# Attention cores: masks added to the bias on GpSimd, high parts of the queries made on ScalarE

**Profiler page.** How to read it: one execution, slowest core, us unless ns; L and a number is a source line. 1 busy time by engine, 2 the same in 40 slices (tenths; PEclk the granted TensorE clock), 3 DMA queues, 4 the chain that set the end, 5 groups by cost and what they waited for, 6 DMA issues and landing times. The chain is left out here.

```text
span 3379.3 us, 59080 instructions
## 1 busy us (share of the span) xinstructions
PE 2571.7 (76%) x16218; PEld 2001.7 (59%) x16219; DVE 1609.9 (48%) x4408; ACT 1408.5 (42%) x3317; POOL 778.7 (23%) x1016
## 2 busy tenths in 40 slices
PE   5799999982973642794469999998599998172596
PEld 2467777772873541463236677777577777162585
DVE  3477766641113134122676776664588883224011
ACT  2466667731221321231336666774254542043121
POOL 0122232212013034003122223231233320304001
PEclk9999999995987866897789999999899999595798
DMA  3022221102851746212002212220200000282785
GB/s 105 32 81 68 73 78 64 56 15 76 317 120 41 236 140 248 86 56 70 26 4 81 83 58 85 68 73 14 72 1 1 0 0 10 94 264 66 272 318 184
DMA packets 146045, 315.58 MB, mean 93 GB/s; under 512 B 22006, under 2 KB 97142, under 8 KB 139488
## 3 DMA queue, kind: packets, MB, share of 16 engines
q1 hardware_dynamic: 133600, 281.91, 24.9%
q0 software_dynamic: 12288, 31.83, 3.3%
HBM read 270.25 MB, written 53.55 MB: 96 GB/s over the span
## 5 line engine op out<-in xcount | busy, mean ns | idle before, releaser
L748 DVE CUSTOM_DVE_ANT_0 prob_l<-ps_s,bias_l,nsn 128x1024 f32<-128x1024 f32 (+3 forms) x256 | 277.1, 1082 | 184.0 <-DVEq L747 181.9
L681 PE MATMUL ps_s<-khi,stage 128*128 128x512 f32 (+5 forms) x768 | 341.9, 445 | 0.0
L948 POOL DMA_INDIRECT yg<-slot_outputs,slot x128 | 129.4, 1011 | 867.2 <-PEq L87 460.4
L812 ACT ACTIVATE prob_l<-prob_l,nmax 128x1024 f32<-128x1024 f32 (+3 forms) x256 | 252.2, 985 | 66.2 <-DVE nmax L748 63.0
L681 PE MATMUL ps_s<-klo,stage 128*128 128x512 f32 (+5 forms) x768 | 264.0, 344 | 0.0
L675 PE MATMUL ps_s<-km,ident 128*128 128x384 bf16 (+5 forms) x704 | 217.2, 308 | 10.6 <-POOL stage L655 10.0
L714 PE MATMUL ps_o<-pT_l,v 128*64 128x256 f32 x1664 | 207.8, 387 | 0.0
L646 POOL COPY nsn<-nsn 128x4 f32 (+1 forms) x128 | 24.1, 188 | 783.1 <-DVE diff L765 649.8
L1490 ACT ACTIVATE hT<-ps_h,ws 128x128 f32<-128x128 f32 x320 | 91.4, 369 | 264.3 <-PE ps_h L1463 264.3
L655 POOL TENSOR_TENSOR stage<-qo,stage 64x256 fp32r<-64x256 f32 x256 | 188.2, 735 | 47.3 <-POOLq L654 47.3
L804 ACT ACTIVATE pT_l<-ps_pt 128x512 f32<-128x512 f32 x256 | 152.9, 597 | 99.4 <-PE ps_pt L689 96.2
(11 more groups left out here) (323 smaller groups left out, 6043.3 us busy)
## 6 DMA issues: line engine op xcount, KB each, us to landing
ws<-in_L_ffn_experts_dram SPq DMA_DIRECT2D x40, 2052.0 KB, 7.5
ws<-in_L_cond_experts_dram SPq DMA_DIRECT2D x80, 384.0 KB, 4.3
xs<-slot_rows SPq DMA_DIRECT2D x160, 128.0 KB, 3.4
slot_outputs<-ys SPq DMA_DIRECT2D x160, 128.0 KB, 3.8
bias_l<-in_fside_16xSxS_dram SPq DMA_DIRECT2D x16, 512.0 KB, 3.5
mlp_w<-in_L_ffn_experts_dram SPq DMA_DIRECT2D x8, 1024.0 KB, 14.4
bias_by_partition<-bias_table SPq DMA_DIRECT2D x1, 8192.0 KB, 33.6
bias_l<-bias_by_partition SPq DMA_DIRECT2D x16, 512.0 KB, 3.5
```

What stands on the lines that cost most here:

```text
L681: ins = pe.matmul(ps_s[:, u, at:at + hi - lo], stage[:, x.s, x.h % 2, x.h // 2, :], att[part][:, b * S + lo:b * S + hi], start=False, stop ...
L748: dve.tensor_tensor_reduce(out=spans(x, prob), in0=scored(x), in1=spans(x, bias), scale=-1.0, scalar=nsn[:, s, h:h + 1], op0=ALU.add, op1= ...
L812: act.activation(prob[x.s][:, x.h, 0:x.W], prob[x.s][:, x.h, 0:x.W], ACT.Exp, bias=nmax[:, x.s, x.h:x.h + 1], scale=-1.0, accum_out=rsum[: ...
L948: gp.indirect_dma_start(out=yg[:, k, t, :], out_offset=None, in_=self.ys_dram[0:self.n_slots, :], in_offset=bass.IndirectOffsetOnAxis(ap=s ...
```

**Old kernel.**

- median of 3 runs: 3378.38 us (3377.28 to 3379.7)
- profiled execution, own time: 3381.03 us
- its span in the profile: 3379.3 us
- TensorE busy / weight loads: 2571.7 us (76%) / 2001.7 us (59%)
- VectorE / ScalarE / GpSimd busy: 1609.9 / 1408.5 / 778.7 us
- mean granted TensorE clock: 0.894 of full speed
- score products, first to last start: 147.7 to 2298.8 us, in two stretches, one per core

**Task.**

```python
sim = jnp.einsum('bhid,bjd->bhij', q, k)
sim = sim + bias                       # (16, n, n) bias, with a null column in front
sim = jnp.where(causal_mask, neg, sim)
sim = jnp.where(mask_p[:, None, None, :], sim, neg)
attn = jax.nn.softmax(sim, axis=-1)
out = jnp.einsum('bhij,bjd->bhid', attn, v)
```

**Modification.** GpSimd adds the masks to the bias in SBUF, in two additions per tile: the padding mask (`km`) on the columns ahead of the diagonal block and the causal one (`dm`) on the last block. The mask products leave TensorE, and with them the split of wide tiles into equal halves. As the masks differ by batch, the bias is loaded once per batch. ScalarE makes the high parts; its other stages stand four tiles further back. GpSimd keeps the null scores and the low parts, now spread over the tiles of a quad.

```diff
@@ -544,7 +544,9 @@
 
         bias_in = [[ph.sem() for _ in range(4)] for _ in range(2)]
         sp_b = ph.sem()
-        gp_s = ph.steps("null hi0 waited0 lo0 hi1 waited1 lo1")
+        gp_s = ph.steps("null waited0 lo0 waited1 lo1")
+        act_q = ph.steps("hi0 hi1")
+        gp_m = ph.steps("free mask diagonal", 8)
         pe_s = ph.steps("scores", 8)
         dve_s = ph.steps("waited neg", 8)
         act_s = ph.steps("exp", 8)
@@ -601,21 +603,6 @@
                     if w < lag:
                         fn(Slot(PAIRS - 1, G - 1, w - lag + 16))
 
-        def halves(x):
-
-            return [(0, x.W)] if x.W <= BANK else [(0, x.W // 2), (x.W // 2, x.W)]
-
-        def scored(x):
-
-            u = x.h % 2
-            if x.W <= BANK:
-                return ps_s[:, u, 0:x.W]
-            return ps_s[:, u, :].rearrange("p (a n) -> p a n", a=2)[:, :, 0:x.W // 2]
-
-        def spans(x, buf):
-            v = buf[x.s][:, x.h, 0:x.W]
-            return v if x.W <= BANK else v.rearrange("p (a n) -> p a n", a=2)
-
         def place(h):
             return slice((h % 2 * 2 + h // 2) * P, (h % 2 * 2 + h // 2 + 1) * P)
 
@@ -625,38 +612,55 @@
                 sp.wait_ge(bias_made, 16)
             for p in range(PAIRS):
                 with sp.Fori(0, G) as g:
-                    for s in range(2):
-                        for h in range(4):
-                            x = Slot(p, g, s * 4 + h)
-
-                            sp.wait_ge(dve_s.sem, dve_s.after("neg", x.n - 8))
-                            sp.sem_inc(sp_b, 1)
-                            sp.dma_start(bias[s][:, h, 0:x.W], bias_src(g * 4 + h, x.qt)).then_inc(bias_in[s][h], 16)
+                    for w in range(16):
+                        x = Slot(p, g, w)
+
+                        sp.wait_ge(dve_s.sem, dve_s.after("neg", x.n - 8))
+                        sp.sem_inc(sp_b, 1)
+                        sp.dma_start(bias[x.s][:, x.h, 0:x.W], bias_src(g * 4 + x.h, x.qt)).then_inc(bias_in[x.s][x.h], 16)
 
         @block.gpsimd
         def _(gp):
             gp_s.open(gp)
 
+            gp_m.open(gp)
+
+            def masks(x):
+
+
+                gp.wait_ge(bias_in[x.s][x.h], (x.pair * 2 + x.b + 1) * 16)
+                if x.h == 1 or x.h == 3 and isinstance(x.quad, int) and x.quad == TB * G * 2 - 1:
+                    gp.wait_ge(gp_m.sem, gp_m.after("diagonal", x.n - 1))
+                else:
+                    gp.wait_ge(gp_s.sem, gp_s.after(("lo0", "", "lo1", "null")[x.h], x.quad + (x.h == 3)))
+                gp.sem_inc(gp_m.sem, 1)
+                first = x.W - P if x.qt else DH
+                own = att["km"][:, x.b, 0:first] if x.qt else att["dm"][:, x.b * S:x.b * S + first]
+                to = bias[x.s][:, x.h, :]
+                gp.tensor_tensor(to[:, 0:first], to[:, 0:first], own, ALU.add).then_inc(gp_m.sem, 1)
+                gp.tensor_tensor(to[:, first:x.W], to[:, first:x.W], att["dm"][:, x.b * S + first:x.b * S + x.W],
+                                 ALU.add).then_inc(gp_m.sem, 1)
+
             def queries(x):
-                if x.h:
+                s, quad, tile, hp = x.s, x.quad, x.b * TB + x.qt, x.h // 2
+                own, other = slice(hp * DH, (hp + 1) * DH), slice((1 - hp) * DH, (2 - hp) * DH)
+                q_t = att["qo"][own, tile, bass.ds(x.g * 2, 2), :]
+                if x.h == 2:
                     return
-                s, quad, tile = x.s, x.quad, x.b * TB + x.qt
-
-                gp.wait_ge(dve_d.sem, dve_d.after("diff", quad - 2))
-                gp.tensor_copy(nsn[:, s], att["nsn"][:, tile, bass.ds(x.g * 4, 4)]).then_inc(gp_s.sem, 1)
-
-                gp.wait_ge(pe_s.sem, pe_s.after("scores", quad * 4 + 3 - 8))
-                for hp in range(2):
-                    own, other = slice(hp * DH, (hp + 1) * DH), slice((1 - hp) * DH, (2 - hp) * DH)
-                    q_t = att["qo"][own, tile, bass.ds(x.g * 2, 2), :]
-                    gp.tensor_copy(stage[own, s, hp], q_t).then_inc(gp_s.sem, 1)
-                    gp.wait_ge(gp_s.sem, gp_s.after(f"hi{hp}", quad))
-                    gp.sem_inc(gp_s.sem, 1)
-                    gp.tensor_tensor(stage[other, s, hp], q_t, stage[own, s, hp].bitcast(F32),
-                                     ALU.subtract).then_inc(gp_s.sem, 1)
-                    gp.wait_ge(gp_s.sem, gp_s.after(f"lo{hp}", quad))
-
-            units(gp, (0, queries))
+                gp.wait_ge(gp_m.sem, gp_m.after("diagonal", x.n - 2))
+                if x.h == 0:
+
+                    gp.wait_ge(dve_d.sem, dve_d.after("diff", quad - 2))
+                    gp.tensor_copy(nsn[:, s], att["nsn"][:, tile, bass.ds(x.g * 4, 4)]).then_inc(gp_s.sem, 1)
+                    return
+                gp.wait_ge(act_q.sem, act_q.after(f"hi{hp}", quad))
+                if hp == 0:
+                    gp.wait_ge(gp_s.sem, gp_s.after("null", quad))
+                gp.sem_inc(gp_s.sem, 1)
+                gp.tensor_tensor(stage[other, s, hp], q_t, stage[own, s, hp].bitcast(F32),
+                                 ALU.subtract).then_inc(gp_s.sem, 1)
+
+            units(gp, (2, masks), (0, queries))
 
         @block.tensor
         def _(pe):
@@ -668,18 +672,11 @@
                 if x.h == 0:
                     pe.wait_ge(gp_s.sem, gp_s.after("lo1", x.quad))
                 pe.wait_ge(dve_s.sem, dve_s.after("neg", x.n - 2))
-                for j, (lo, hi) in enumerate(halves(x)):
-                    at = j * BANK
-                    diagonal = P if hi == W else 0
-                    if hi - lo > diagonal:
-                        pe.matmul(ps_s[:, u, at:at + hi - lo - diagonal], c["ident16"][:], att["km"][:, b, lo:hi - diagonal],
-                                  start=True, stop=False, skip_group_check=True)
-                    if diagonal:
-                        pe.matmul(ps_s[:, u, at + hi - lo - P:at + hi - lo], c["ident16"][:], att["dm"][:, b * S + W - P:b * S + W],
-                                  start=hi - lo == P, stop=False, skip_group_check=True)
+                for lo in range(0, W, BANK):
+                    hi = min(lo + BANK, W)
                     for part in ("khi", "klo"):
-                        ins = pe.matmul(ps_s[:, u, at:at + hi - lo], stage[:, x.s, x.h % 2, x.h // 2, :],
-                                        att[part][:, b * S + lo:b * S + hi], start=False, stop=part == "klo", skip_group_check=True)
+                        ins = pe.matmul(ps_s[:, u, lo:hi], stage[:, x.s, x.h % 2, x.h // 2, :], att[part][:, b * S + lo:b * S + hi],
+                                        start=part == "khi", stop=part == "klo")
                 ins.then_inc(pe_s.sem, 1)
 
             def transposes(x):
@@ -740,13 +737,12 @@
                     dve.wait_ge(pe_u.sem, pe_u.after("second", x.long - 4))
                 else:
                     dve.wait_ge(pe_t.sem, pe_t.after("first", x.n - 8))
-                if x.b == 0:
-                    dve.wait_ge(bias_in[s][h], (x.pair + 1) * 16)
+                dve.wait_ge(gp_m.sem, gp_m.after("diagonal", x.n))
                 dve.wait_ge(dve_s.sem, dve_s.after("neg", x.n - 1))
                 dve.wait_ge(pe_s.sem, pe_s.after("scores", x.n))
                 dve.sem_inc(dve_s.sem, 1)
-                dve.tensor_tensor_reduce(out=spans(x, prob), in0=scored(x), in1=spans(x, bias), scale=-1.0,
-                                         scalar=nsn[:, s, h:h + 1], op0=ALU.add, op1=ALU.min,
+                dve.tensor_tensor_reduce(out=prob[s][:, h, 0:x.W], in0=ps_s[:, h % 2, 0:x.W], in1=bias[s][:, h, 0:x.W],
+                                         scale=-1.0, scalar=nsn[:, s, h:h + 1], op0=ALU.add, op1=ALU.min,
                                          accum_out=nmax[:, s, h:h + 1]).then_inc(dve_s.sem, 1)
 
             def second_blocks(x):
@@ -790,7 +786,7 @@
 
         @block.scalar
         def _(act):
-            for s in (act_s, act_t, act_o, act_d):
+            for s in (act_s, act_t, act_o, act_d, act_q):
                 s.open(act)
 
             def outputs(x):
@@ -819,7 +815,17 @@
                     act.wait_ge(dve_f.sem, dve_f.after("nvp", x.quad - 2))
                     act.activation(p0[:, x.s], diff[:, x.s], ACT.Exp).then_inc(act_d.sem, 1)
 
-            units(act, (11, outputs), (4, first_blocks), (0, exponentials), (2, null_probability))
+            def high_parts(x):
+                if x.h % 2 == 0:
+                    hp = x.h // 2
+                    own = slice(hp * DH, (hp + 1) * DH)
+                    if hp == 0:
+
+                        act.wait_ge(pe_s.sem, pe_s.after("scores", x.quad * 4 + 3 - 8))
+                    act.activation(stage[own, x.s, hp], att["qo"][own, x.b * TB + x.qt, bass.ds(x.g * 2, 2), :],
+                                   ACT.Copy).then_inc(act_q.sem, 1)
+
+            units(act, (15, outputs), (8, first_blocks), (4, exponentials), (6, null_probability), (0, high_parts))
 
 
 def out_phase(nc, pool, c, att, wo, g):
```

**Estimate beforehand.** The prediction took GpSimd to need 4.1 us per pair (3.5 work, 0.6 waits), no less than before, and the circle 0.15 us more; over 256 pairs that is plus 38 us, 3416 us, range 3280 to 3510.

**Effect.** The edit cost 7.8% of the run time.

| | before | after |
|---|---|---|
| median, us (lowest to highest, 8 runs each) | 3379.14 (3373.74 to 3384.84) | 3642.07 (3635.78 to 3657.54) |
| ratio, 95% interval | | 1.0781 (1.0764 to 1.0799) |
| profiled execution, own time / span, us | 3381.03 / 3379.3 | 3644.12 / 3642.4 |

The change costs 263 us, outside the predicted range on the side that was forecast. Over the 256 pairs of a long and a short tile that is 1.03 us: about 4.1 us before, about 5.1 us after.

A forecast was written before the change was run, and what follows sets the result against it.

The forecast's parts named there:

- TensorE bounds the attention cores before the change: Attention cores before the change: each lasts as long as TensorE is fed, busy 509 of 513 us in the first.
- Taking the mask products away is worth 60 to 80 us per core to TensorE: TensorE in the attention cores: without mask products, relief of 60 to 80 us per core, about 3.5 us per pair.
- GpSimd's additions: 2.67 us per pair: Mask additions on GpSimd: four per pair at 1.69 ns a column and 0.18 us fixed, 1.94 + 0.72 = 2.67 us.
- GpSimd's handovers: 0.6 us per pair: GpSimd instructions waiting for one another: some 3.5 waits per pair at 0.18 us each, 0.6 us.
- Together 4.1 us of GpSimd per pair, as much as the pair took before: GpSimd per pair: 3.5 us of work plus 0.6 us of waits make 4.1 us, no less than before.
- The circle adds 0.15 us per pair, counted only where it exceeds GpSimd's own work: Low part waiting on ScalarE, exponentials, scores: in long quads exceeds GpSimd's own work, 0.15 us more per pair.
- The low part waits for ScalarE's high part, behind exponentials: GpSimd's low part waits for ScalarE's high part, which stands behind the previous quad's exponentials; these need masks and scores.
- Doubled bias loads have room: Bias loaded once per batch: the doubled loads fit, as DMA is at 0.23.
- The way to the other side: Attention cores: GpSimd waits nearly vanish, circle hidden, 3.6 us per pair, 128 us less, 3250 us; chance of faster 0.36.

**Why the prediction was right in direction and wrong in size.**

The change made the kernel slower by 263 us (3379.14 to 3642.07 us); 38 us were forecast. Three words first. A pair is a long and a short tile of one head; the two cores have 256. A handover is the time from one GpSimd instruction to the next that waits for it. The circle is a chain through four engines: a low part on GpSimd, the scores on TensorE, VectorE's sum and minimum, ScalarE's exponential; then, because the engines work in order, the next high part comes behind that exponential and the next null scores come behind VectorE's difference (minimum less null scores), and the next low part needs both.

Two causes were shown by runs, of about the same weight. **The order of the work, which closes the circle, cost 155 us.** With every instruction kept, and only four buffers instead of two for query parts and null scores, the high parts four tiles earlier in ScalarE's order and the masks four tiles later in GpSimd's (the loosened order), the kernel took 3487.5 us. **GpSimd's own pace cost the other 108 us**, net of what TensorE gained: with the loosened order GpSimd was busy 331 of 400 us, and its longest waits were its own handovers. With the first addition of each tile (the padding mask) left out as well, the kernel took 3306.5 us in one run, 73 us under the kernel before, so those additions cost 181 us. When they were left out first, in the order of the change, they gave back 203 us (3438.7 us, one run), and loosening the order then gave 132 us. Which of the two causes is called the larger depends on which is taken away first.

Point by point:

- *TensorE bounds the attention cores before the change.* Right: busy 509 of 513 us, and 398 of 400 again once the high parts alone were on ScalarE in the loosened order.
- *Taking the mask products away is worth 60 to 80 us per core to TensorE.* At the lower end for TensorE's own work: before the change it was busy 398.9 us for 98 pairs, and with the loosened order and without the first additions 380.1 us for 106 pairs, each in 400 us. That is 4.07 and 3.59 us per pair, 0.48 us less, or about 62 us per core. The kernel gained less, 73 us in both cores together or about 37 us each, because TensorE was then busy 380 of 400 us and no longer all the time.
- *GpSimd's additions: 2.67 us per pair.* They took 770.8 us / 256 = 3.01 us. The rate was taken from additions of two f32 inputs, 1.69 ns a column; with a bf16 mask as second input a column took 1.95 ns. The Trainium skill, in "GPSIMD Engine Reference", section "4.1 Engine selection", advises VectorE for elementwise additions and calls two-input operations about twice as slow on GpSimd. The trace agrees as far as it goes: the addition of 896 columns took 1923 ns there, while VectorE's add with a running minimum over the same width, with one input in PSUM, took 1149 ns.
- *GpSimd's handovers: 0.6 us per pair.* Measured in the loosened order: 69 of 400 us idle, almost all its own, at about 4.5 us per pair, thus about 0.8 us. A plain wait for its last instruction cost 0.18 us as forecast, and those ahead of a low part 0.34 to 0.47 us.
- *Together 4.1 us of GpSimd per pair, as much as the pair took before.* **This term of the sum was too small:** it is 4.5 us with the loosened order, and the 0.4 us too little are the 108 us. They come from the additions and the handovers, which were both put too low.
- *The circle adds 0.15 us per pair, counted only where it exceeds GpSimd's own work.* **This is the step whose mechanism failed.** The circle was named, but no working was given for its size, and it costs 155 us / 256 = 0.6 us per pair on top of GpSimd's 4.5 us. If the longer of the two alone had counted, the change would have taken about as long as it does at GpSimd's own pace, 3488 us; without the first additions the order of the change took 3439 us; with both it took 3642 us. The trace shows one way in which they add up: at 2213.73 us a high part was ready, but its low part stood behind two additions in GpSimd's order until 2215.86 us. And the circle binds with GpSimd nearly empty: with the high parts alone on ScalarE and no addition on GpSimd, the same order cost 141 us over the kernel before, with GpSimd busy 72 of 400 us. A long and a short quad together took 18.6 us there, against 16.1 us for the same widths in the kernel before. Loosening the order took that kernel to 3385 us.
- *The low part waits for ScalarE's high part, behind exponentials.* Right but incomplete. In 200 to 600 us GpSimd also waited for VectorE's difference ahead of the null scores (36 us, and 19 us that the profile puts down to ScalarE), and low parts stood behind masks in GpSimd's own order. With the high parts back on GpSimd and the masks kept there, the kernel took 3698 us, more than the change, and the wait for VectorE's difference remained at 35 of 400 us.
- *Doubled bias loads have room.* Nothing in the traces speaks against it: the DMA share rose from 0.23 to 0.36, and to 0.49 in the fastest run. In both cores together GpSimd waited 4.9 us (2.6 + 2.3) for bias loads.
- Not foreseen: when TensorE waited, its granted clock fell. In 200 to 600 us it was 0.92, after 1.00 before the change; the last section has the detail. How much of the 155 us this makes was not separated. But loosening the order gave 133 us with the high parts alone on ScalarE, and 132 us without the first additions, where the clock was 1.00 in either order, so most of the 155 us does not need a lower clock.

So of the 1.03 us that a pair became slower, 0.15 us were forecast; about 0.4 us of the rest are GpSimd's pace and about 0.45 us the circle. That the direction came out right hung on little: GpSimd's 4.1 us just equalled the pace before, and only the 0.15 us made the forecast slower. Measured, the kernel stayed slower than before with either cause taken away (3488 us with the loosened order, 3439 us without the first additions).

The way to the other side, a gain of 128 us with handovers and circle nearly vanishing, needed a GpSimd pair of 3.6 us; its additions, low part and null scores alone took (770.8 + 187.2 + 24) / 256 = 3.8 us.

**What to carry to other kernels.**

Before moving a step to another engine, follow the chain from that step's output once around to its next input, and count the in-order engines it passes: each adds whatever stands ahead in its order, and idle time on the receiving engine does not shorten it. Do not assume that such a chain hides behind an engine's own work: work that stands in the chain makes it longer, as the additions did here. The chain cost almost nothing here (3385 against 3380 us) once the moved step had four buffers and stood four tiles earlier; which of the two did it was not tried. Try such a placing on the moved step alone, since there the cost shows undisturbed. And price elementwise work on GpSimd with the types it will have, and with a handover for each dependent instruction.

**What the runs showed of the hardware.**

After a wait TensorE's granted clock was low, in this stretch of the changed kernel: it did nothing from 2214 to 2217 us; then it was granted 0.50, the lower level of 1.2 GHz, until about 2220.5 us, although it was busy, and then 1.00, the level of 2.4 GHz. The windows view (busy us and instructions of TensorE, its weight loads, VectorE, ScalarE and GpSimd, then the granted clock, the DMA share and GB/s):

```profile
2214.00:2217.00 3.00, 0.00 (x0) 0.00 (x0) 0.96 (x3) 1.24 (x4) 2.58 (x3) 1.00 0.17 45
2217.00:2218.60 1.60, 1.51 (x4) 1.33 (x5) 0.00 (x0) 0.00 (x0) 1.50 (x1) 0.50 0.00 0
2218.60:2220.50 1.90, 1.90 (x9) 1.62 (x8) 1.36 (x4) 0.55 (x2) 0.52 (x2) 0.52 0.00 0
2220.50:2224.00 3.50, 3.50 (x28) 2.30 (x26) 1.80 (x4) 2.04 (x5) 2.84 (x4) 1.00 0.46 125
```

The first score product after the wait took 0.79 us in place of the 0.48 us that its like took at 2203.31 us in the same trace. And an addition on GpSimd of an f32 and a bf16 input took 1.95 ns a column (429 ns for 128 columns, 1923 for 896), against 1.69 ns for two f32 inputs (1907 ns for 1024 columns, 7084 for 4096); whether the type or other engines' traffic makes the difference was not tried.
